# Tokenizer passages, next roots, key banks and spread router weights in a three-part transformer kernel

## The chip, the cores and the metric

The kernel runs on one core of a Trainium2 chip. The metric is the device time of one execution in microseconds (us), lower is better. A core has TensorE (PE in the profile, with its weight loads as PEld), VectorE (DVE), ScalarE (ACT), GpSimd (POOL) and SyncE (SP, SPq where it issues DMAs), each with its own instruction stream, and they wait for each other through semaphores.

## The reference

All data is float32. A tokenizer of four Fourier layers works on 128 images of 64x64 pixels with 32 channels:

```python
h = layer_norm(x @ fc0_w + fc0_b, ln0_g, ln0_b)
for i in range(4):
    x1 = spectral_conv(h, w1[i], w2[i])          # rfft2, 12x12 modes mixed over channels, irfft2
    x2 = einsum('bchw,oc->bohw', h, conv_w[i]) + conv_b[i]
    h = layer_norm(x1 + x2, ln_g[i], ln_b[i]);  h = gelu(h) if i < 3 else h
h = fc3(gelu(fc2(gelu(fc1(h)))))                 # one number per pixel
```

Its 64 rows of 64 numbers per image, with a class token ahead, are 65 tokens of width 64. Then come, both with a residual, a selective scan (projections, softplus, a linear recurrence over 65 tokens with 16 states) and a transformer block: causal attention with 4 heads and rotary positions, and a router that picks 2 of 8 gated experts (hidden 170) per token.

## The kernel before, in words

**Tokenizer.** Images are handled in 64 pairs. A layer is a *pass* over the pairs (`pe_mid`, `act_mid`, `dve_mid`; `*_first` lifts the pixels, `*_last` holds the head) and a *mix* over 12 rows of frequencies (`pe_mix`, `act_mix`, `dve_mix`). A pass reads activations from `act_scratch` and spectra from `spectrum_out`, and writes activations and `spectrum_in`; a mix reads `spectrum_in` as `sb_x_in`, multiplies by the mixing weights and writes `spectrum_out`. The mixing weights of a row are loaded (`w_raw`), centred on DVE (`dve_center`, L1041 and L1044), combined on PE by four matmuls (`pe_combine`, L978) and copied on DVE (`dve_mix`, L1055) before PE can use them (L1005). All loads and stores are issued by SP in program order. Two **passages** join these stages. At the *entry* of a mix SP loads two `w_raw` (L1190), then in `sp_layer` twelve small tensors (L1062 to L1075: the pointwise convolution's weight and bias, four quarters each of gain and shift, two rows broadcast), then the first `x_in` (L963). DVE's `dve_layer` waits for all of these, and prepares the convolution together with one PE matmul (L1091), then comes the first centring. At the *exit* SP waits for the last `spectrum_out` store and then loads `act_in` (L252) and `z_in` (L254) of the first pair.

**Block.** The 128 images are 16 groups of 8. The loop `windows` runs w from -1 to 16; in *round* w the engines work on the scan of group w+1, the attention of group w and the experts of group w-1, so rounds 1 to 14 hold all three. A round has a head (scan projections L1822 to L1824, router, queries and keys, the choice of the two experts in 21 small DVE steps, 16 exponentials `dA` on ACT) and 27 *slots* in which each engine does a piece of the scan, of the attention and of an expert in an order that is written out by slot numbers (`DRIVE_AT`, `SCAN_AT`, `READ_AT`, `OUT_AT`, `X2_AT` and others). Three slots belong to an expert: PE multiplies by `w1` (L1705), `w3` (L1710) and `w2` (L1718), ACT applies silu (L2009), DVE multiplies (L2165). The router's weight of expert x is spread over the partitions by a PE matmul with `pick` into bank 3 (`gate_cast`, L1691), from which DVE makes `ug` (L2161). After the slots come the norms of the next round: ACT squares, logs and exponentials (L1921, L1925), PE means, DVE Newton steps (L2062 to L2070), which end in `xn`, `xf` and `ue`. Early in a round SP stores the scan's rows (L1645) and issues 24 loads of 260 KB that spread them over the partitions (L1630), then waits until the old tokens are read (`h_read`, in slot `SKIP_AT`) and issues 32 loads of the next ones.

Of the kernel before, what the change touches and what calls it, by code (L numbers as in the profile page):

```python
# [101 lines left out]
def build_tokenizer(nc, io, place, h0, debug=None):  # L102
# [3 lines left out]
    with ExitStack() as ctx:  # L106
# [75 lines left out]
        layer_in = sem("layer_in")  # L182
        set_up = sem("set_up")
# [59 lines left out]
        def sp_load(e, P, p, n, first):  # L243
# [6 lines left out]

            at_least(e, h_ready, 8 * P + 4 * p - 4)
            e.dma_start(act_in[p][:, :], act_d[n]).then_inc(ld[p], 16)  # L252
            for i in range(2):
                e.dma_start(z_in[p][:, :].rearrange("q (g i m) -> q i g m", g=8, i=2)[:, i],  # L254
                            y_d[n * 2 + i].rearrange("q (g m) -> q g m", g=8)).then_inc(zl[p], 16)
# [716 lines left out]
        def pe_combine(e, m, p, layer):  # L972

            q, q0 = 2 * m + p, NY * layer
            e.wait_ge(w_cen_s, q0 + q + 1)
            for s in range(4):
                since(e, w_mix_s, 4 * q0, 4 * (q - 1) + s + 1)
                e.matmul(COMBINED[s][:, 0:NK * C], const("combine")[:, 128 * s:128 * s + 128], w_cen[p][:, :],  # L978
                         start=True, stop=True).then_inc(combined, 1)

        def pe_mix(e, m, p, layer, more):
# [13 lines left out]

            turn(0)
# [51 lines left out]
        def dve_mix(e, m, p, layer):  # L1048

            q, q0 = 2 * m + p, NY * layer  # L1050
            since(e, y_pe, 4 * q0, 4 * (q - 1))
            for s in range(4):
# [3 lines left out]
                              COMBINED[s][:, 0:NK * C].rearrange("r (k g c) -> r k g c", g=8, c=4)).then_inc(w_mix_s, 1)  # L1056


        def sp_layer(e, n, layer, norm):

            if layer is not None:
                e.dma_start(conv_raw[:, :], io["conv_w"][layer]).then_inc(layer_in, 16)  # L1062
                e.dma_start(bias_raw[:, :], io["conv_b"][layer].unsqueeze(1)).then_inc(layer_in, 16)
            g, b = norm
            for u in range(4):
                if layer is not None and u < 2:

                    e.wait_ge(st_a[u], 16 * halves * (layer + 1))
                elif layer is not None:

                    e.wait_ge(st_x[u - 2], 32 * halves * (layer + 1))
                e.dma_start(gain[32 * u:32 * u + 32, :], g.unsqueeze(1)).then_inc(layer_in, 16)
                e.dma_start(shift[32 * u:32 * u + 32, :], b.unsqueeze(1)).then_inc(layer_in, 16)
            e.dma_start(gain_row[:, :], g.partition_broadcast(128)).then_inc(layer_in, 16)
            e.dma_start(shift_row[:, :], b.partition_broadcast(128)).then_inc(layer_in, 16)  # L1075

        def dve_layer(e, n):
            e.wait_ge(layer_in, 160 + 192 * (n + 1))
# [4 lines left out]
            e.tensor_copy(conv_col[:, :], TP[:, 0:C]).then_inc(conv_set, 1)  # L1083
# [45 lines left out]
        def _(e):  # L1129
# [47 lines left out]
            def mix(layer):  # L1177
                for p in range(2):
                    sp_mix_load(e, 0, p, layer)
# [1159 lines left out]
```

## Time and profile before

| | |
|---|---|
| median of 3 runs | 7341.99 us (7340.01 to 7343.35) |
| profiled execution | 7339.24 us |
| its span, first to last instruction | 7337.5 us |
| PE, DVE, ACT, POOL busy | 90%, 63%, 60%, 51% |
| mean granted clock | 0.953 of full speed |
| issues of act_scratch, act_in | 256 each, 1024 KB |
| issues of blk_rows_b and blk_rows_bb | 128 each, 260 KB |

Shares are of the whole span. The tokenizer takes the first 5.78 ms, in the order pass, mix, pass and so on; in the slices of the profile the POOL row falls to 0 where the last pass ends. A mix is a short stretch between two passes. The block is the rest, and its full rounds repeat with a period that the start of L1951 gives: 6561.84, 6653.99 us.

### The profile page before, as it was taken

The page shows a single profiled execution, that of the slowest core. Times are in us where ns is not written, and L with a number is a line of the kernel's source. Part 1 is how long each engine was busy: PE and PEld are TensorE (multiplying, and loading weights), DVE is VectorE, ACT ScalarE, POOL GpSimd, SP SyncE. Part 2 cuts the span into 40 slices and gives each one's busy share as a digit, 9 for nine tenths or more (in the row PEclk, how much of TensorE's full clock was granted, in tenths as well). Part 3 has the DMA queues.
Part 4 walks back from the last instruction along what each step waited for, and adds up shares of the span by engine and source line. Part 5 has one row for each costly group of instructions (what it writes and reads, how often), then busy time and mean ns, then how long its engine had stood idle before and what let it go on. Part 6 is the DMA issues. An engine that isn't in the chain of part 4 may idle for free. (4 is left out here: it accounts for less than half of the span.)

```text
span 7337.5 us, 138677 instructions
## 1 busy us (share of the span) xinstructions
PE 6634.3 (90%) x43890; PEld 4056.0 (55%) x43890; DVE 4609.9 (63%) x7185; ACT 4417.8 (60%) x8385; POOL 3735.1 (51%) x1348
## 2 busy tenths in 40 slices
PE   8999799999799998899998899999999578888888
PEld 3444566666566665666665544444444255555555
DVE  8999477777477776577776333333333477777774
ACT  5666466766466766466765577777777434444443
POOL 8999278777178776277775244444444100000000
PEclk9999899999899999999999999999999788888888
DMA  2333455554455554555554311111111333333330
GB/s 98 112 110 113 168 164 165 166 170 158 167 169 165 167 169 150 175 169 165 166 170 146 126 47 53 48 47 47 54 47 47 104 81 74 74 74 74 74 74 3
DMA packets 597030, 835.12 MB, mean 114 GB/s; under 512 B 451944, under 2 KB 493032, under 8 KB 531304
## 3 DMA queue, kind: packets, MB, share of 16 engines
q1 hardware_dynamic: 596968, 834.34, 36.6%
q8 instruction: 33, 0.54, 0.0%
q14 instruction: 29, 0.24, 0.0%
HBM read 477.60 MB, written 356.58 MB: 114 GB/s over the span
## 5 line engine op out<-in xcount | busy, mean ns | idle before, releaser
L949 POOL TENSOR_TENSOR sb_rstd<-sb_var,sb_minus_half 128x16 f32<-128x16 f32 x1280 | 3689.7, 2899 | 2047.8 <-DVE sb_var L900 1019.6
L691 DVE TENSOR_TENSOR sb_unit<-H,sb_rstd 128x512 f32<-128x512 f32 x768 | 529.1, 689 | 684.0 <-POOL sb_rstd L949 545.9
L508 PE MATMUL H<-sb_conv_block,sb_act_in 128*128 128x128 f32 x6144 | 825.3, 283 | 35.4 <-DMA sb_act_in<-act_scratch 28.7
L508 PEld LDWEIGHTS H<-sb_conv_block,sb_act_in 128*128 128x128 f32 x6144 | 731.6, 192 | 150.1 <-issue 140.9
L613 ACT ACTIVATE sb_act_px<-sb_unit 128x512 f32<-128x512 f32 x768 | 484.0, 630 | 499.5 <-DVE sb_unit L697 499.5
L2295 POOL TENSOR_TENSOR blk_pos<-blk_pos,blk_mag 128x260 f32<-128x260 f32 x32 | 22.8, 734 | 1337.3 <-ACT blk_mag L1961 1337.3
L636 ACT ACTIVATE sb_act_out<-TC 128x512 f32<-128x512 f32 x768 | 447.7, 583 | 180.8 <-PE TC L523 180.8
L912 DVE COPY sb_act_out<-TC 128x512 f32<-128x512 f32 x256 | 177.0, 691 | 595.3 <-PE TC L758 595.3
L775 PE MATMUL M<-sb_dense,sb_fc_w 128*64 128x512 f32 x2048 | 521.7, 609 | 30.4 <-ACT sb_dense L858 25.4
L697 DVE TENSOR_TENSOR sb_unit<-sb_unit,sb_shift_row 128x512 f32<-128x512 f32 x768 | 531.4, 692 | 26.1
L694 DVE TENSOR_TENSOR sb_unit<-sb_unit,sb_gain_row 128x512 f32<-128x512 f32 x768 | 531.2, 692 | 26.2
L684 DVE TENSOR_REDUCE sb_var<-sb_square 128x16 f32<-128x528 f32 x768 | 501.1, 694 | 69.7 <-ACT sb_square L606 69.7
L523 PE MATMUL TC<-sb_table,sb_act_px 128*128 128x128 f32 x3072 | 485.0, 281 | 62.5 <-ACT sb_act_out L636 62.1
L858 ACT ACTIVATE sb_dense<-M,sb_fc_shifted 128x512 f32<-128x512 f32 x512 | 323.8, 683 | 291.3 <-PE H L767 291.3
L537 PE MATMUL TP<-sb_act_px,sb_table 128*52 128x256 f32 x3072 | 496.5, 402 | 0.0
L523 PEld LDWEIGHTS TC<-sb_table,sb_act_px 128*128 128x128 f32 x3072 | 333.4, 142 | 256.0 <-ACT sb_act_px L613 218.6
L606 ACT ACTIVATE sb_square<-H 128x512 f32<-128x512 f32 x768 | 417.0, 600 | 94.7 <-PE H L516 94.7
L2009 ACT ACTIVATE blk_silu<-bank 114x260 f32<-114x260 f32 x384 | 148.6, 387 | 524.0 <-PE bank L1710 523.8
L516 PE MATMUL H<-sb_v_sb,sb_table 52*128 52x512 f32 x1536 | 433.7, 641 | 0.0
L495 PEld LDWEIGHTS M<-sb_table,sb_z_in 96*52 96x52 f32 x6144 | 357.5, 128 | 113.3 <-issue 81.8
L495 PE MATMUL M<-sb_table,sb_z_in 96*52 96x128 f32 x6144 | 404.6, 274 | 0.0
L864 ACT ACTIVATE sb_dense<-M,sb_fc_bias 128x512 f32<-128x512 f32 x512 | 352.0, 688 | 85.0 <-PE M L775 60.2
(274 smaller groups left out, 12749.6 us busy)
## 6 DMA issues: line engine op xcount, KB each, us to landing
act_scratch<-sb_act_out SPq DMA_DIRECT2D x256, 1024.0 KB, 3.9
sb_act_in<-act_scratch SPq DMA_DIRECT2D x256, 1024.0 KB, 5.3
spectrum_in<-sb_f_sb SPq DMA_DIRECT2D x512, 78.0 KB, 1.8
sb_x_in<-spectrum_in SPq DMA_DIRECT2D x48, 832.0 KB, 4.4
spectrum_out<-sb_y_sb SPq DMA_DIRECT2D x48, 832.0 KB, 4.6
sb_z_in<-spectrum_out SPq DMA_DIRECT2D x512, 78.0 KB, 5.1
blk_rows_b<-scan_rows SPq DMA_DIRECT2D x128, 260.0 KB, 6.6
blk_rows_bb<-scan_rows SPq DMA_DIRECT2D x128, 260.0 KB, 7.5
```

Source lines behind the costliest of these rows:

```text
L495: mm = e.matmul(M[u][64 * t:64 * t + 52, 128 * g:128 * g + 128], z, gb[:, t], start=True, stop=True, skip_group_check=True)
L508: e.matmul(H[j][:, 128 * u:128 * u + 128], act_in[p][:, 128 * b:128 * b + 128], conv_block[:, :], start=(u == 0), stop=False, skip_group_c ...
L523: mm = e.transpose(TC[:, 128 * u:128 * u + 128], act_px[k % 2][:, 128 * u:128 * u + 128], const("ident"))
L537: mm = e.matmul(dst, const("f1"), src[:, :, 16 * h:16 * h + 16], start=True, stop=True, skip_group_check=True)
L613: e.activation(act_px[k % 2][:, :], unit[k % 2][:, :], gelu).then_inc(px_ready, 1)
L636: e.activation(act_out[q][:, 512 * k:512 * k + 512], TC[:, :], ACT.Copy).then_inc(act_ready, 1)
L684: e.tensor_reduce(var[j][:, :], square[j % 2][:, :].rearrange("p (y c) -> p y c", c=C + 1), AX.X, ALU.add).then_inc(var_ready, 1)
L691: e.tensor_tensor(rows, H[k][:, :].rearrange("p (y c) -> p y c", c=C), rstd[k][:, :].unsqueeze(2).to_broadcast([128, 16, C]), ALU.mult).th ...
L694: e.tensor_tensor(rows, rows, gain_row[:, :].unsqueeze(1).to_broadcast([128, 16, C]), ALU.mult).then_inc(scaled, 1)
L697: e.tensor_tensor(rows, rows, shift_row[:, :].unsqueeze(1).to_broadcast([128, 16, C]), ALU.add).then_inc(affine_ready, 1)
L775: mm = e.matmul(FC1[w][64 * v:64 * v + 64, :], fc2_w[:, :], dense1[2 * w + v][:, :], start=True, stop=True, skip_group_check=True)
L949: e.tensor_tensor(rstd[j][:, :], var[j][:, :], minus_half[:, :], ALU.pow).then_inc(rstd_ready, 1)
```

## The change

Five things are changed.

1. **Entry of a mix.** Convolution weight, bias and the first two `w_raw` of the next layer are loaded early in the pass before it (`sp_conv`, with a semaphore of its own). Gain and shift by quarters are only used by the head, and are loaded once at the start. When a pass ends, SP waits for its last spectrum stores, loads `x_in`, then the two rows and the first two `act_in`. PE and DVE prepare convolution and first mixing weights in the banks H, ahead of PE's waits for the pass's last copies; PE's first transposes of a mix wait for the fourth copy of the mixing weights. In the last layer the head's fold follows the combine on PE and the first centring on DVE.
2. **Exit of a mix.** SP loads only the spectra and then the next layer's four small tensors. At the very start SP issues four loads more ahead of the images.
3. **Roots.** Guesses and Newton steps of scan and experts for the next round move from the head of a round to slot 24 (ACT) and to the end of the slots (DVE), ahead of those of the attention. `MEAN_AT` is 22 (23), `H1_AT` 24 (25), the reload of ACT's table comes in slot 23 behind the experts' square.
4. **Keys** go to banks 1 and 2, where they wait for the reads of the scan's projections, and no longer for the queries' rotation in banks 5 and 6.
5. **Router's weights.** Only experts 0 and 1 are spread by PE; the first of these matmuls stands in slot 0 behind `w1`. Those of experts 2 to 7 go through device memory: one store of `gate_t` and, after a wait for it, two loads into `gate_w`. The skip term uses one matmul with `xs = xn + xf` (POOL), in slot 12 (9).

```diff
+        def sp_conv(e, layer):
+            e.dma_start(conv_raw[:, :], io["conv_w"][layer]).then_inc(conv_in, 16)
+            e.dma_start(bias_raw[:, :], io["conv_b"][layer].unsqueeze(1)).then_inc(conv_in, 16)
+            for p in range(2):
+                e.dma_start(w_raw[p][:, :], io["w_mix"][layer, p]).then_inc(w_in[p], 16)
...
             def layer_body(layer, last):
 
                 for p in range(2):
-                    e.dma_start(w_raw[p][:, :], io["w_mix"][layer, p]).then_inc(w_in[p], 16)
-
+                    e.wait_ge(st_x[p], 32 * halves * (layer + 1))
+                for p in range(2):
+                    sp_mix_load(e, 0, p, layer)
                 e.wait_ge(act_ready, 8 * halves * (layer + 1))
-                sp_layer(e, layer + 1, layer, (io["ln_g"][layer], io["ln_b"][layer]))
+                sp_rows(e, (io["ln_g"][layer], io["ln_b"][layer]))
+                for p in range(2):
+                    e.wait_ge(st_a[p], 16 * halves * (layer + 1))
+                    sp_load_act(e, halves * (layer + 1), p, p)
                 mix(layer)
...
             def body(layer, last):
-                e.wait_ge(h_ready, 8 * halves * (layer + 1))
-
                 e.wait_ge(unit_ready, 8 * halves * (layer + 1))
+                pe_layer(e, layer)
+                pe_combine(e, 0, 0, layer)
                 e.wait_ge(act_ready, 8 * halves * (layer + 1))
                 e.wait_ge(f2_ready, 2 * halves * (layer + 1))
-                pe_layer(e, layer)
...
+            def spread_gates(g):
+                wait(e, "gate_rows", g)
+                e.dma_start(gates_d[g].rearrange("i f -> (i f)").rearrange("(p t) -> p t", t=TOK),
+                            gate_t[:, :]).then_inc(gates_stored, 16)
+                e.wait_ge(gates_stored, 16 * (g + 1))
+                for i in range(2):
+                    e.dma_start(gate_w[D * i:D * i + D, :],
+                                gates_d[g, i, TOK * CAST:TOK * NE].partition_broadcast(D)).then_inc(gates_in, 16)
...
                     if isinstance(gs, int) and gs == 0:
                         e.dma_start(experts[:, :], io["expert_weights"]).then_inc(experts_in, 16)
+                    if moe:
+                        spread_gates(gx)
...
                     x = n // PARTS + (n > 0)
-                    wait(e, "gate_cast", g, x + 1)
-                    e.tensor_tensor(ug[x % 2][:, :], ue[:, :], B[3][:, 0:TOK], ALU.mult).then_inc(sig["ug"], 1)
+                    if x < CAST:
+                        wait(e, "gate_cast", g, x + 1)
+                        weight = B[3][:, 0:TOK]
+                    else:
+                        if x == CAST:
+                            e.wait_ge(gates_in, 32 * (g + 1))
+                        weight = gate_w[:, TOK * (x - CAST):TOK * (x - CAST) + TOK]
+                    e.tensor_tensor(ug[x % 2][:, :], ue[:, :], weight, ALU.mult).then_inc(sig["ug"], 1)
...
                     if n == MEAN_AT:
                         scan_square(w + 1, scan1)
+                    if n == X2_AT:
                         moe_square(w + 1, moe1)
+                        if moe:
+                            e.preload_act_table_set("natural_log_exp_and_others")
                     if n == H1_AT:
                         if attn:
                             wait(e, "residual", ga)
                         scan_result(w + 1, attn1)
+                    if n == VARIANCE_AT:
+                        guesses(w + 1, scan1, moe1)
                 attention_square(w + 1, attn1)
```

SP's stream in a full round. Before:

```order
L1645 DMA scan_rows<-blk_bc 128x260
L1630 DMA blk_rows_b<-scan_rows 64x1040 x2
L1630 DMA blk_rows_bb<-scan_rows 64x1040 x2
L1636 DMA out_dram<-blk_fin 65x8x64
...
L1630 DMA blk_rows_c<-scan_rows 64x1040 x8
L1626 DMA blk_h_in<-tokens 4x4x64 x32
```

With the change (twelve loads of `blk_rows_b` and `blk_rows_bb` are left out in both):

```order
L1674 DMA scan_rows<-blk_bc 128x260
L1648 DMA blk_rows_b<-scan_rows 64x1040 x2
L1648 DMA blk_rows_bb<-scan_rows 64x1040 x2
L1663 DMA out_dram<-blk_fin 65x8x64
...
L1648 DMA blk_rows_c<-scan_rows 64x1040 x8
L1654 DMA gate_rows<-blk_gate_t 16x260
L1658 DMA blk_gate_w<-gate_rows 64x1560 x2
L1644 DMA blk_h_in<-tokens 4x4x64 x32
```

The store and the two loads of the router's weights stand behind all 24 row loads and ahead of the token loads. DVE's stream in slots 3 and 4 of a full round, with the change:

```order
L2215 TENSOR_TENSOR blk_hid<-blk_silu,bank 114x260
L2135 TENSOR_TENSOR blk_rows_b<-blk_rows_b,blk_du 128x1040
L2139 TENSOR_TENSOR blk_rows_bb<-blk_rows_bb,blk_dub 128x1040
L2143 TENSOR_TENSOR blk_rows_b<-blk_rows_b,blk_rows_bb 128x1040
L2169 TENSOR_TENSOR blk_sc<-bank,blk_tables 65x260
L2211 TENSOR_TENSOR blk_ug<-blk_ue,blk_gate_w 128x260
L2215 TENSOR_TENSOR blk_hid<-blk_silu,bank 114x260
```

Nothing is reordered here; `blk_ug` of expert 2 now reads `blk_gate_w`, and waits for its two loads. PE's stream from the keys to slot 0, with the change:

```order
L1879 MATMUL bank<-blk_un,blk_weights 128x260
L1880 MATMUL bank<-blk_un,blk_wk_rot 128x260
L1884 MATMUL bank<-blk_tables,blk_lg 16x65 x4
L1731 MATMUL bank<-blk_res,blk_tables 128x260
L1736 MATMUL bank<-blk_ue,blk_experts 114x260
L1722 MATMUL bank<-blk_gate_t,blk_pick 128x260
L1745 MATMUL bank<-blk_ug,blk_experts 114x260
L1722 MATMUL bank<-blk_gate_t,blk_pick 128x260
```

Before, the first `pick` matmul stood ahead of the one of `blk_res`; the later ones, of experts 2 to 7, are gone.

## Rows read from the trace of the kernel before

**Rows 1.** Windows of round 6558.86 to 6651.02, core 0:
```profile
core 0: us, PE busy (x) PEld busy (x) DVE busy (x) ACT busy (x) POOL busy (x), PEclk, DMA share, GB/s
6582.50:6631.00 48.50, 44.70 (x197) 30.92 (x198) 47.80 (x60) 15.74 (x33) 0.00 (x0) 0.93 0.22 52
```
**Rows 2.** Timeline, entry of the second mix: start us, us, engine, instruction, [idle before <-releaser]
```profile
1846.35 1.63 PE L559 MATMUL M<-sb_f_sb,sb_table 128*48 128x416 f32 x4 [0.61 <-ACT sb_f_sb L623]
1848.57 0.79 SPq L264 DMA_DIRECT2D spectrum_in<-sb_f_sb  x2
...
1856.78 0.90 SPq L963 DMA_DIRECT2D sb_x_in<-spectrum_in  x2
1859.75 0.21 DVE L1079 COPY sb_conv_rep<-sb_conv_raw 32x128 f32<-32x128 f32 x1 [19.92 <-DMA sb_shift_row<-in_ln_b_dram]
1860.22 0.63 PE L1091 MATMUL TP<-sb_table,sb_conv_rep 32*128 32x32 f32 x2 [12.24 <-DVE sb_bias_cols L1081]
...
1868.13 1.08 PE L992 MATMUL H<-sb_table,sb_x_in 128*128 128x128 f32 x8
1868.33 0.88 DVE L1055 COPY sb_w_mix<-M 128x416 f32<-128x416 f32 x1 [0.33 <-PE M L978]
...
1869.51 0.48 PE L1005 MATMUL H<-sb_w_mix,sb_x_t 128*128 128x128 f32 x2 [0.30 <-ACT sb_x_t L1023]
```
**Rows 3.** Timeline, entry of the fourth mix:
```profile
3989.70 1.63 PE L559 MATMUL M<-sb_f_sb,sb_table 128*48 128x416 f32 x4 [0.60 <-ACT sb_f_sb L623]
...
4012.99 0.49 PE L1005 MATMUL H<-sb_w_mix,sb_x_t 128*128 128x128 f32 x2 [0.22 <-ACT sb_x_t L1023]
```
**Rows 4.** Timeline, exit of the second mix, and of the fourth (last row):
```profile
1970.28 0.35 SPq L252 DMA_DIRECT2D sb_act_in<-act_scratch  x1
1970.67 1.32 SPq L254 DMA_DIRECT2D sb_z_in<-spectrum_out  x2
...
1975.88 2.07 PE L508 MATMUL H<-sb_conv_block,sb_act_in 128*128 128x128 f32 x8 [9.73 <-DMA sb_act_in<-act_scratch]
1977.88 3.26 PE L495 MATMUL M<-sb_table,sb_z_in 96*52 96x128 f32 x32
...
4122.97 1.96 PE L730 MATMUL H<-sb_table,sb_z_in 96*52 96x128 f32 x16 [10.24 <-DMA sb_z_in<-spectrum_out]
```
**Rows 5.** Timeline, start of the program:
```profile
18.82 0.64 PE L294 MATMUL M<-sb_table,sb_image_in 128*96 128x128 f32 x2 [7.53 <-DMA sb_image_in<-in_x_dram]
```
**Rows 6.** DMA issues, last number us to landing, of 6580.0 to 6580.9, 6562.3, 6564.6:
```profile
blk_rows_c<-scan_rows SPq DMA_DIRECT2D x2, 260.0 KB, 13.0
scan_rows<-blk_bc SPq DMA_DIRECT2D x1, 130.0 KB, 2.2
blk_rows_b<-scan_rows SPq DMA_DIRECT2D x1, 260.0 KB, 3.6
```
**Rows 7.** Windows, while the row loads move, columns as in rows 1:
```profile
6566.00:6592.40 26.40, 20.63 (x71) 12.65 (x72) 18.63 (x46) 13.77 (x32) 1.51 (x3) 0.81 1.02 246
```
**Rows 8.** Timeline of that round, slots, columns as in rows 2:
```profile
6575.76 5.03 SPq L1630 DMA_DIRECT2D blk_rows_c<-scan_rows  x8
...
6586.80 0.41 DVE L2161 TENSOR_TENSOR blk_ug<-blk_ue,bank 128x260 f32<-128x260 f32 x1
...
6597.36 0.70 PE L1691 MATMUL bank<-blk_gate_t,blk_pick 16*128 16x260 f32 x2
...
6605.09 0.69 PE L1705 MATMUL bank<-blk_ue,blk_experts 128*114 128x260 f32 x2 [3.47 <-ACT blk_silu L2009]
...
6629.81 1.23 DVE L2113 TENSOR_TENSOR blk_rows_c<-blk_rows_c,blk_rows_b 128x1040 f32<-128x1040 f32 x1
```
**Rows 9.** Timeline of that round, from the last silu to the next projection:
```profile
6641.09 0.39 ACT L2009 ACTIVATE blk_silu<-bank 114x260 f32<-114x260 f32 x1 [3.12 <-PE bank L1710]
...
6647.81 0.43 DVE L2062 SCALAR_TENSOR_TENSOR blk_sn_y<-blk_sn_y 128x260 f32<-128x260 f32 x1 [5.87 <-ACT blk_sn_y L1925]
...
6651.02 1.21 PE L1822 MATMUL bank<-blk_xn,blk_w_delta 128*128 128x260 f32 x2 [3.46 <-DVE blk_xf L2247]
```

More of the change, by code:

```diff
@@ L974, in pe_combine @@
             q, q0 = 2 * m + p, NY * layer
+            banks = H if isinstance(m, int) and q == 0 else COMBINED
             e.wait_ge(w_cen_s, q0 + q + 1)
@@ L1050, in dve_mix @@
             q, q0 = 2 * m + p, NY * layer
+            banks = H if isinstance(m, int) and q == 0 else COMBINED
             since(e, y_pe, 4 * q0, 4 * (q - 1))
@@ L1142, in _, with one_pass @@
             e.dma_start(fc3_bias[:, :], io["fc3_b"].partition_broadcast(128)).then_inc(param_in, 16)
-            sp_layer(e, 0, None, (io["ln0_g"], io["ln0_b"]))
-            def one_pass(first, last, start):
+            for u in range(4):
+                e.dma_start(gain[32 * u:32 * u + 32, :], io["ln_g"][LAYERS - 1].unsqueeze(1)).then_inc(param_in, 16)
+                e.dma_start(shift[32 * u:32 * u + 32, :], io["ln_b"][LAYERS - 1].unsqueeze(1)).then_inc(param_in, 16)
+            sp_rows(e, (io["ln0_g"], io["ln0_b"]))
+            sp_conv(e, 0)
+            def one_pass(first, last, start, layer=None):
                 base = start
@@ L1642, in window @@
                     store(gx - 1)
+                if moe and not scan:
+                    spread_gates(gx)
                 if scan:
@@ L1732, in scan_slot @@
                         wait(e, "v_copied", attn)
-                    e.matmul(B[7][:, 0:TOK], wskip[:, :], xn[:, :], start=True, stop=False, skip_group_check=True)
-                    e.matmul(B[7][:, 0:TOK], wskip[:, :], xf[:, :], start=False, stop=False, skip_group_check=True)
+                    wait(e, "both", g)
+                    e.matmul(B[7][:, 0:TOK], wskip[:, :], xs[:, :], start=True, stop=False, skip_group_check=True)
                     e.matmul(B[7][:, 0:TOK], const("ident"), h_in[:, :], start=False, stop=False,
@@ L1938, in window, with before @@
                     guess(moe_n, "x")
+            def before(w, scan, attn, moe):
+                scan_square(w, scan)
+                guesses(w, scan, moe)
+            def window(w, scan, attn, moe, scan1, attn1, moe1):
+                gs, ga, gx = w + 1, w, w - 1
+                old = moe and not (isinstance(gx, int) and gx == 0)
                 if attn:
@@ L2215, in gate_steps, with roots @@
                 return shifted, probabilities, first, second
-            def window(w, scan, attn, moe, scan1, attn1, moe1):
-                gs, ga, gx = w + 1, w, w - 1
-                shifted, probabilities, first, second = gate_steps(gx)
+            def roots(w, scan, moe):
+                gs, gx = w + 1, w - 1
                 if scan:
@@ L2247, in window, with before @@
                     e.tensor_copy(by_token(xf[:, :]), by_token(xn[:, :])[:, :, ::-1]).then_inc(sig["flipped"], 1)
+            def before(w, scan, attn, moe):
+                roots(w, scan, moe)
+            def window(w, scan, attn, moe, scan1, attn1, moe1):
+                gs, ga, gx = w + 1, w, w - 1
+                shifted, probabilities, first, second = gate_steps(gx)
                 if attn:
@@ L2283, in window @@
                         expert_slot(gx, n)
-            windows(e.Fori, lambda *at: None, window)
+                roots(w + 1, scan1, moe1)
+            windows(e.Fori, before, window)
         @block.gpsimd
@@ L2298, in window @@
                         e.tensor_tensor(dst[:, :], pos[k][:, :], src[:, :], ALU.mult).then_inc(sig["du"], 1)
+                    e.tensor_tensor(xs[:, :], xn[:, :], xf[:, :], ALU.add).then_inc(sig["both"], 1)
             windows(e.Fori, lambda *at: None, window)
```

112 lines of the change are left out of this document (57 added, 55 removed).

## The prediction

> **What bounds the kernel now.** I read the page's slices for the stages, then timelines of the places that the change touches, then windows and DMA issues for what ends the waits there. Inside the passes nothing is changed; only their joints are, and the block.
>
> The *entry* of a mix is a chain of waits with idle engines. In the second one PE ends the pass at 1847.98 (1846.35 + 1.63); SP issues the last spectrum stores until 1849.36 and then 14 loads before `x_in` at 1856.78; DVE stands 19.92 us, the last of them for `shift_row`, the convolution's matmul comes at 1860.22, the last copy of the mixing weights ends at 1869.21, and the first product starts at 1869.51 [rows 2]. The *exit* is a DMA round trip: after the wait for the stored spectra `act_in` is issued at 1970.28 and PE starts 5.6 us later, although only `z_in`, issued right behind, depends on the mix [rows 4].
>
> In a full round of the block (92.16 us; it starts with L1822 at 6558.86 and the next at 6651.02 [rows 9]) three things bind in turn. From 6582.5 to 6631.0 DVE is busy for 47.80 of 48.50 us [rows 1]: its wide scan and attention steps set the pace, though PE looks almost as full (44.70 us). From 6631.0 on PE works off its backlog until the last silu at 6641.09, and the rest is a chain of small steps: table load, squares, logs, Newton steps from 6647.81, then the projections at 6651.02 [rows 9]. The DMA queue is the fourth: from 6566.0 to 6592.4 its 16 engines are busy all the time (share 1.02) at 246 GB/s [rows 7], and a row load issued at 6580.3 lands 13.0 us later, against 3.6 us for the first one [rows 6]. Before, nobody waits for this.
>
> All sums are against the profiled execution of 7339.24 us, which lies 2.75 us under the median of 7341.99.
>
> **Entries.** The chain from the convolution's matmul to the last weight copy took 1869.21 - 1860.22 = 9.0 us and stays as it is, but now starts when PE ends the pass: 1847.98 + 9.0 = 1857.0. The first transposes now wait for this; the product follows 1.4 us behind them (1868.13 to 1869.51 [rows 2]), at 1858.4. That is 11.1 us earlier. `x_in` doesn't hold it: the stores issued by 1849.36 land after some 2 us (2.2 for the larger row store [rows 6]), so `x_in` is issued near 1851.5. I bound its landing by rows 4, where 1 MB issued at 1970.28 lets PE start 5.6 us later: at most 1857.1. PE may come out of this chain, which now has one more pause of a microsecond, at half clock; I take off 0.5. Three entries give 3 x 10.6 = 31.8. In the fourth the fold now stands behind the combine, so DVE's four copies can't overlap the four matmuls (3 us), and fold and second centring add another 1.5: 4012.99 - 3991.33 = 21.7 us between pass and product [rows 3] become 14.5 (10.4 + 3 + 1.5, less 0.4), a gain of 7.2; I take 6.7. **Entries: -38.5.** SP also loads `act_in` (2 MB) there ahead of the third `w_raw`; at the 0.4 MB/us of that load this delays `w_raw` to about 1863, 1 us before its centring would make the second product late. I cost it at nothing; without that cover it is 1 to 2 us an entry.
>
> **Exits.** `z_in` is issued at once, two by 1971.6. They land, as the stores did, in 2 to 3 us (I take 2.6), at 1974.2, against PE's 1977.88 for the same step [rows 4]; the convolution's first step is done earlier in PE's idle time. PE again starts slowly: less 0.6, so 3 x 3.1 = 9.3; the fourth 4122.97 to about 4120.9, 2.0. **-11.** Bounds: 0 if `z_in` takes its old time, 14 at best. The four small loads behind `z_in` lie in time in which SP waits for the pass.
>
> **Start.** Four more issues at 0.4 to 0.5 us (0.79 us for two [rows 2]) stand ahead of the images, for which PE waited until 18.82 [rows 5]: **+2**.
>
> **A full round of the block.** *Router's weights.* Their store is issued behind the last of 24 row loads, at 6580.8 (6575.76 + 5.03 [rows 8]). The queue is served in the order of issue: landing times grow from 3.6 to 13.0 us as the backlog does [rows 6]. So the 16 KB store moves when the row loads end, 6592.4 [rows 7], and has landed at 6593.4. Only then are the two loads issued, from 6593.5: 2 x 399 KB are 3.2 us at 246 GB/s, the rest of a landing is 3.6 less 1.1 us of data = 2.5 [rows 6]. They land at **6599.2**. DVE wants them in slot 4, for `ug` of expert 2, at 6586.80 [rows 8]. It then stands, and with it all that is queued behind: `hid`, masks, both softmax shifts, the second drive; PE waits for `hid` one slot later. This happens inside the stretch that DVE bounds, so it is lost in full: **+12.4**. The projections' start fixes the row loads, so head gains don't shorten it, except that PE's shorter pause may keep its clock at the upper level and bring the row store 1.3 us forward; at even chances -0.7. PE restarts at half clock after standing still, but DVE has the shift and the drive (6 us) to do meanwhile: +0.7.
>
> By the Trainium skill (DMA: Bandwidth & Descriptors, section "Latency and other measured facts") the access latency of device memory, the main part of a DMA's fixed cost, grows from 0.2 to 2 us under load. The row store's 2.2 us was taken on an idle queue; by the page the store behind 24 loads would land up to 1 us later, and the block's sum would be 14 us higher.
>
> *Casts and skip.* Six `pick` matmuls (0.63 us from start to start, 0.70 each [rows 8]) and one of the skip's leave PE, and the skip moves into the 3.47 us for which PE stood before slot 12's `w1` [rows 8]. While DVE bounds this is worth nothing; it lets PE enter the tail without backlog. There I follow DVE: after READ 3 (6629.81 + 1.23 [rows 8]) PE still needs `wo` 1.8, the centring 0.4, the last scan product 1.8 and two slots of three matmuls, 0.44 us each, which puts the last silu at 6637.1 instead of 6641.09: **-4.0** (2.3 if only the three late casts count, 5.3 if nothing else holds PE).
>
> *Roots.* The scan's guess now stands ahead of the attention's square. After the silu: square 0.3, table 1.3, `h1` 0.3, two logs and one exponential 1.2 bring DVE's first Newton step 3.5 us behind it instead of 6.7 (6641.09 to 6647.81 [rows 9]): **-3.2**; the 3.2 us of Newton steps stay.
>
> *Keys, first cast.* The keys no longer wait for the rotation, but DVE's 21 choice steps end later than either, so nothing; the first cast behind `w1` saves 1.2 us in slot 0, which DVE's stand swallows: nothing. xs is 0.7 us of an idle POOL.
>
> Sum per round: 12.4 - 0.7 + 0.7 - 4.0 - 3.2 = **+5.2**, times 14 = **+73**. Rounds -1, 0, 15 and 16 have no row loads ahead of router weights: -0.5, -3.5, -6, -6 by the same terms, **-16**.
>
> **Total:** 7339.2 - 38.5 - 11 + 2 + 73 - 16 = 7348.7; with 2.75 for the median, **7351**. So some 65 us are won and more is given back in fourteen stalls.
>
> **The rivals.** *(A) Slower.* The same stall, but PE's half clock after it costs DVE more (masks and `hid` come late in slots 5 to 7), the store takes its landing time under load, and the tail gains only the late casts: 5.2 + 1 + 0.7 + 1.7 = 8.6 at most, I take 8 per round: 7351 + 14 x 2.8 = 7390. It decides from 5.6 us a round on, where the sum passes 0.2% above before. For it: the clock's mean is 0.93 already in this stretch [rows 1]. Against: READ and scan steps need no PE.
> *(B) Half in time.* The small store passes the queued loads and lands at 6583; the loads, issued at once, are still behind the rows, and land at 6596.8: 2.4 us less, 7317.
> *(C) No stall.* Store and loads are served beside the row loads, and `gate_w` is there at 6586.8. Then the head's 1.2 us count as well: -(4.0 + 3.2 + 1.2) = -8.4 a round, 7339.2 - 63.5 - 118 + 2.75 = 7160. Against B and C stand the landing times of rows 6.
> By the Trainium skill (same page, "Queues, rings and completion order") each DMA engine consumes a ring's descriptors in order, and SP has one ring on each of the 16; by that rule neither B nor C can happen, and the trace agrees (13.0 us).
> *(D)* That a part doesn't act: the entries' gain is bounded by rows 2 between 7 and 12 us each, so it can't turn the sum.
>
> **Chances.** Forecast 55%, A 23%, B 12%, C 10%. 0.2% (15 us) is about what a measurement can tell from no change: 7327 to 7357. The forecast case, 7351 give or take 15, has 3 below, 32 inside, 20 above; A is 23 above; B 10 below and 2 inside; C 10 below: faster 0.23, same 0.34, slower 0.43. The range leaves out C and the end of A: 7300 to 7400. The forecast case alone is 7330 to 7375.
>
> **What would show it.** Entry: from PE's end of a pass to the first product 10.5 us (21.5 before). Exit: PE's first spectrum step 3.5 us behind the first `z_in` issue. Round: `ug` of expert 2 released by the DMA `gate_w` after 10 to 13 us, with PE's clock falling there; DVE's first Newton step 3.5 us behind the last silu; period near 97.4 us. The prediction is wrong if DVE doesn't wait in slot 4, or if DVE stops being the bound behind the stall.

## The result, and the profile after

The changed kernel takes 7438.84 us (median of 4 runs, 7435.08 to 7440.22) against 7341.00 us for the one before; the ratio is 1.0132, 95% interval 1.0116 to 1.0148. It is 98 us slower; forecast were 7351 and a range to 7400.

| | before | after |
|---|---|---|
| profiled execution, its span | 7339.24, 7337.5 | 7440.22, 7438.4 |
| PE, DVE, ACT, POOL busy | 90, 63, 60, 51% | 89, 62, 59, 50% |
| mean granted clock | 0.953 | 0.942 |
| first `bc` of the block | 5784.42 | 5751.23 |
| mean period of the full rounds | 92.13 | 102.41 |
| last `bc` to the end of the span | 222.7 | 227.0 |

The starts of the ACT instruction that writes `bc` (one in each of rounds -1 to 14) split the 100.9 us: the tokenizer won 33.2, rounds -1 and 0 won 3.9, the 13 periods between the 14 full rounds lost 133.7, and the stretch from the last `bc` on lost 4.3. This last stretch still holds round 14, which by itself lost some 10.3; rounds 15 and 16 thus won 6.0.

The chain that ended last, on the page of after (share of the span by engine, then by line):

```profile
PE 8%; DVE 4%; DMA 4%; SPq 3%; issue 2%; ACT 1%; DVEq 0%; ACTq 0%
SPq L1648 3%; DMA gate_rows<-blk_gate_t 3%; PE bank L1745 2%; PE bank L1736 2%; PE bank L1776 1%; PE bank L1753 1%; DMA blk_gate_w<-gate_rows 1%; DVE blk_rows_b L2135 1%; DVE blk_rows_bb L2139 1%; PE bank L1810 1%; DVE blk_hid L2215 1%; SPq L1644 0%; DVE blk_sm L2185 0%; DMA scan_rows<-blk_bc 0%; DVE blk_rows_b L2151 0%
```

Three of its entries are new and are one path: SP issuing 24 row loads, the store of `gate_t` behind them, and the loads of `gate_w`. The waits of DVE in 5880 to 7311 us (total, times, longest):

```profile
DVE blk_ug L2211 <- DMA blk_gate_w<-gate_rows: 163.7, 14, 13.1
DVE blk_hid L2215 <- ACT blk_silu L2049: 151.0, 93, 3.4
DVE blk_ug L2211 <- PE bank L1722: 67.6, 28, 2.5
```

So each full round waits once, 11.7 us on the mean. One such round of after (its `bc` is at 6597.01), engine by engine in one timeline; columns as in [rows 2]:

```profile
6594.89 0.68 PE L1857 MATMUL bank<-blk_xn,blk_w_delta 128*128 128x260 f32 x2 [1.56 <-DVE blk_xf L2296]
...
6607.46 0.60 PE L1884 MATMUL bank<-blk_tables,blk_lg 65*16 65x65 f32 x4 [5.83 <-DVE blk_lg L2262]
...
6611.08 5.03 SPq L1648 DMA_DIRECT2D blk_rows_c<-scan_rows  x8
...
6616.30 0.45 SPq L1654 DMA_DIRECT2D gate_rows<-blk_gate_t  x1
...
6629.07 1.15 SPq L1658 DMA_DIRECT2D blk_gate_w<-gate_rows  x2
...
6634.88 0.43 DVE L2211 TENSOR_TENSOR blk_ug<-blk_ue,blk_gate_w 128x260 f32<-128x260 f32 x1 [10.60 <-DMA blk_gate_w<-gate_rows]
...
6661.89 0.69 PE L1745 MATMUL bank<-blk_ug,blk_experts 128*114 128x260 f32 x2 [2.74 <-DVE blk_hid L2215]
...
6678.76 1.24 DVE L2157 TENSOR_TENSOR blk_rows_c<-blk_rows_c,blk_rows_b 128x1040 f32<-128x1040 f32 x1
...
6690.04 0.39 ACT L2049 ACTIVATE blk_silu<-bank 114x260 f32<-114x260 f32 x1 [2.13 <-PE bank L1745]
...
6693.51 0.43 DVE L2105 SCALAR_TENSOR_TENSOR blk_sn_y<-blk_sn_y 128x260 f32<-128x260 f32 x1 [2.63 <-ACT blk_sn_y L1954]
...
6696.72 0.68 PE L1857 MATMUL bank<-blk_xn,blk_w_delta 128*128 128x260 f32 x2 [1.56 <-DVE blk_xf L2296]
```

The store's data lands 12.6 us after its issue (13.3 on the mean of rounds 1 to 13), the two loads are issued at once, and DVE goes on 5.8 us behind their issue. From the last READ (6678.76) to the last silu (6690.04) it is 11.28 us, to the hundredth what [rows 8, 9] have (6629.81 to 6641.09). This distance is no measure of how late PE is: in both kernels the READ itself waits for PE, through the silu and the `hid` ahead of it. In after:

```profile
6678.00 0.39 ACT L2049 ACTIVATE blk_silu<-bank 114x260 f32<-114x260 f32 x1 [0.66 <-PE bank L1745]
6678.42 0.42 DVE L2215 TENSOR_TENSOR blk_hid<-blk_silu,bank 114x260 f32<-114x260 f32 x1
```

`hid` starts 0.03 us behind this silu's end, and the READ 0.34 us behind the start of `hid`; before, the three starts (6629.05, 6629.47, 6629.81) lie alike. If PE is later still, the READ moves with it, and the delay shows in the table's line that ends at the last READ. From that silu to the first Newton step it is 3.47 us instead of 6.72. The same round cut by five marks, means over rounds 1 to 13:

| | before | after | after less before | forecast |
|---|---|---|---|---|
| `bc` to `ug` of expert 2 | 24.93 | 38.35 | +13.4 | +11.7 |
| to the last READ | 43.02 | 44.30 | +1.3 | +0.7 |
| to the last silu | 11.28 | 11.11 | -0.2 | -4.0 |
| to the first Newton step | 6.72 | 3.47 | -3.25 | -3.2 |
| to the next `bc` | 6.19 | 5.18 | -1.0 | 0 |
| period | 92.13 | 102.41 | +10.3 | +5.2 |

In the tokenizer, the entry of the second mix in after:

```profile
1844.08 0.63 PE L1099 MATMUL H<-sb_table,sb_conv_rep 32*128 32x32 f32 x2
...
1854.23 0.49 PE L1017 MATMUL H<-sb_w_mix,sb_x_t 128*128 128x128 f32 x2 [0.22 <-ACT sb_x_t L1035]
...
1865.32 2.08 PE L1017 MATMUL H<-sb_w_mix,sb_x_t 128*128 128x128 f32 x8 [3.09 <-DVE sb_w_mix L1068]
```

and its DMA issues from 1840 to 1856 (last number us to landing):

```profile
sb_act_in<-act_scratch SPq DMA_DIRECT2D x2, 1024.0 KB, 9.8
sb_x_in<-spectrum_in SPq DMA_DIRECT2D x2, 832.0 KB, 5.4
sb_w_raw<-in_w_mix_dram SPq DMA_DIRECT2D x1, 208.0 KB, 10.4
```

From the pass's end to the first product it is now 10.1 us instead of 21.5. But the third `w_raw`, queued behind 2 MB of `act_in`, lands 10.4 us after its issue, PE stands 3.09 us for it and does the next 8 matmuls in 2.08 us, where the same line takes 1.06 to 1.16 at full clock. From first to last product the four mixes take 104.2, 99.9, 99.7 and 99.2 us instead of 96.8, 96.3, 96.9 and 99.3: 13.7 us of what the entries win are lost inside the mixes of this execution (in the trace of e1, with the same tokenizer, its four mixes lose 8.3). The exit of the second mix:

```profile
1958.50 2.69 SPq L263 DMA_DIRECT2D sb_z_in<-spectrum_out  x4
...
1962.43 0.89 PE L504 MATMUL M<-sb_table,sb_z_in 96*52 96x128 f32 x6 [6.15 <-DMA sb_z_in<-spectrum_out]
```

Last product to first spectrum step takes 8.3 us, before it took 12.1. Not all of this is kept: from its first spectrum step to its end the pass behind the first mix takes 944.9 us (before 941.4), the next two 943.0 and 943.2 (941.5, 941.6), 6.7 us in all. No run separates what lengthens them.

### The profile page after: what moved, and what is told of

Same layout as the page of the kernel before. It is cut to its first block and busy times, and to the rows that moved or that the text cites. A ratio compares the mean times of both kernels' runs of the same rounds, so it can differ in the third digit from the quotient of the medians.

```text
span 7438.4 us, 138339 instructions
## 1 busy us (share of the span) xinstructions
PE 6615.1 (89%) x43666; PEld 4044.8 (54%) x43666; DVE 4617.5 (62%) x7185; ACT 4421.1 (59%) x8385; POOL 3748.4 (50%) x1364
## 5 line engine op out<-in xcount | busy, mean ns | idle before, releaser
L706 DVE TENSOR_TENSOR sb_unit<-sb_unit,sb_shift_row 128x512 f32<-128x512 f32 x768 | 531.4, 692 | 26.1
L1745 PE MATMUL bank<-blk_ug,blk_experts 128*114 128x260 f32 x768 | 284.1, 457 | 205.7 <-DVE blk_hid L2215 196.3
```

The source lines that it names most:

```text
L706: e.tensor_tensor(rows, rows, shift_row[:, :].unsqueeze(1).to_broadcast([128, 16, C]), ALU.add).then_inc(affine_ready, 1)
```

## The experiments

Each ran against the kernel before on the same chip (7338.9 to 7342.7 there). "Period" is the mean of the 13 full rounds, "end" the stretch from the last `bc` on.

| | us | ratio, 95% | first `bc` | period | end |
|---|---|---|---|---|---|
| e1 gates early | 7264.1 | 0.9896 (0.9880-0.9913) | 5746.7 | 90.11 | 208.9 |
| e2 casts on PE | 7289.1 | 0.9928 (0.9912-0.9945) | 5744.6 | 91.31 | 226.3 |
| e3 tokenizer only | 7303.0 | 0.9949 (0.9933-0.9966) | 5746.6 | 92.11 | 222.7 |
| e4 act_in late | 7425.4 | 1.0118 (1.0101-1.0135) | 5736.9 | 101.88 | 224.7 |
| e5 keys back | 7257.2 | 0.9890 (0.9873-0.9906) | 5746.0 | 89.75 | 209.0 |
| e6 head filled | 7234.9 | 0.9856 (0.9839-0.9872) | 5750.4 | 88.37 | 211.5 |
| e7 slots overfilled | 7365.5 | 1.0036 (1.0023-1.0048) | 5748.0 | 95.78 | 240.4 |
| e8 roots only | 7292.8 | 0.9939 (0.9922-0.9955) | 5778.7 | 88.98 | 220.8 |
| e9 six casts left out | 7280.1 | 0.9919 (0.9902-0.9935) | 5784.6 | 88.79 | 206.3 |
| e10 head and slots filled | 7189.5 | 0.9794 (0.9777-0.9810) | 5740.7 | 85.35 | 207.9 |
| e11 parts 1 to 3 | 7246.3 | 0.9873 (0.9856-0.9889) | 5735.6 | 88.99 | 220.3 |
| e12 parts 1 to 3, filled | 7242.9 | 0.9870 (0.9853-0.9886) | 5734.1 | 88.99 | 220.1 |

**e1: the router's weights behind 8 of the 24 row loads.**

```diff
                     for k in range(1, CHUNKS):
+                        if moe and k == 2:
+                            spread_gates(gx)
                         spread(gs, rows_b, 0, k, b_in)
...
-                    if moe:
-                        spread_gates(gx)
```

> The changed kernel, but SP issues the store of gate_t and the two loads of gate_w behind the first 8 of the 24 row loads, not behind all. In the changed kernel DVE waits 163.7 us in 14 waits for gate_w. Theory Q (the wait is the queue's backlog of row loads, and it is lost in full): at the time of this store, 14 us behind the projections, the first 8 row loads (2.1 MB) have about been moved, so the store lands in 2 to 3 us instead of 12.6, the loads in 5, and ug of expert 2 finds its data: all but a few of the 164 us come back, 7275 (7260 to 7300). Rival R1 (with the stall gone another wait takes its place, PE restarting late or the row loads that now stand behind the gates' wait coming late at the drives of slots 8 and 13): less than 7 us a round, above 7340. Rival R2 (the tail's 4 us a round of the prediction were only hidden by PE's half clock after the stall): 7275 - 56 = 7220.

7264: theory Q. The DMA issues of one of its rounds (6243 to 6300):

```profile
blk_gate_w<-gate_rows SPq DMA_DIRECT2D x2, 390.0 KB, 4.6
...
gate_rows<-blk_gate_t SPq DMA_DIRECT2D x1, 16.2 KB, 2.7
```

The store lands in 2.7 us instead of 12.6, the median of the two loads is 4.6 us in both kernels, no wait for `gate_w` is left, and the period falls by 12.3 us. The stall was the place in the queue and nothing else. But 90.11 is only 2.0 below the period before, although the roots alone are 3.25: something else in the block still loses. Seven of the thirteen periods are 88.8 to 89.3 us, six 91.0 to 91.6.

**e2: all casts on PE** (`CAST = NE`, no DMAs for them).

> The changed kernel with all eight of the router's weights spread by PE's pick matmuls and none by DMA; entries, exits, roots, keys and the skip's place stay. Theory Q: no stall, and the six casts lie beside DVE's work, so the time is that of e1 within 10 us: 7275. If the casts hold PE in the tail (two of them stand behind slot 15, 0.63 us each, the late three 1.9): 7275 + 14 x 1.3 = 7293 to 7302. If they had been worth the 4.0 us of the prediction's tail term: 7331.

7289, 25 us above e1: 1.2 us a full round (16 us) and 17 us in the stretch behind the last `bc`, of which rounds 15 and 16 have no scan and so less DVE work beside the casts. Neither the 7275 nor the 7331 of the expectation is met, and its theory of casts that hold PE in the tail isn't shown either: the tail is 11.28 us in e2 as in e1, 0.4 of the 1.2 us lie between `ug` of expert 2 and the last READ, and 0.8 between the Newton step and `bc` (5.80 for 4.96), a step that takes 6.2 us, with the projections at half clock, in eight of e2's thirteen rounds and in none of e1's. The spread weights are worth something once they don't stall, mostly in the end rounds.

**e3: parts 1 and 2 alone**, on the block of before.

> The kernel before with parts 1 and 2 of the change alone (entries and exits of the mixes), its block as before. By the two traces the first bc of the block is 33.2 us earlier with the change: 7341 - 33 = 7308. If part of what the block loses came from the tokenizer's new order (SP's queue, the loads at the start) it would be above 7320; if the mixes' lost 14 us were due to something else in the program than these two parts, 7294.

7303 (expected 7308), first `bc` 37.9 us earlier, block unchanged to 0.1 us: the block's loss is the block's own. (The first `bc` of kernels with this same tokenizer differs by up to 7 us between profiled executions.)

**e4: `act_in` behind the tenth row of the mix.**

```diff
                     for p in range(2):
                         sp_mix_load(e, m + 1, p, layer)
                         sp_mix_store(e, m, p, layer)
+            for p in range(2):
+                e.wait_ge(st_a[p], 16 * halves * (layer + 1))
+                sp_load_act(e, halves * (layer + 1), p, p)
```

> The changed kernel with the first two act_in of a pass (2 MB) issued by SP behind the tenth row of the mix instead of ahead of its third w_raw. In the changed kernel the mixes' products run 104.2, 99.9, 99.7 and 99.2 us from first to last against 96.8, 96.3, 96.9 and 99.3 before, and the third w_raw lands 10.6 us after its issue. Theory W (the 2 MB ahead of the third w_raw delay it, DVE centres it 4 us late, PE stands 3 to 4 us and then runs at half clock): the wait before the third row's product falls from 3.1 and 4.2 us to 0.6, the first three mixes get back 7, 3.5 and 3 us: 7425. Rival: row three is late because products start earlier while w_raw is issued no earlier, or the later act_in collides with the last rows' stores: no change, 7436 to 7441.

7425.4 against 7438.8. The line of `w_raw` in the first mix, issue to landing (min, median, max), says in the changed kernel

```profile
DMA to landing us min/median/max: 4.0/4.4/10.6
```

and in e4

```profile
DMA to landing us min/median/max: 4.0/4.4/4.9
```

The first three mixes take 96.0, 96.0 and 97.7 us between first and last product, near the 96.8, 96.3 and 96.9 before the change; the fourth takes 102.4, 3.1 more than in after, and why stays open. Theory W. How much it is worth, more traces say better than one pair: the first `bc` comes at 5744.6 to 5751.2 in the seven with the early `act_in` (after, e1, e2, e3, e5, e6, e7) and at 5734.1 to 5740.7 in the four with the late one (e4, e10, e11, e12), 11 us on the mean.

**e5: keys back in banks 5 and 6, on e1.**

> e1 (7264) with the keys back in banks 5 and 6, where they wait for the queries' rotation, as before the change. In e1 ug of expert 2 comes 26.2 to 27.2 us behind bc, before the change 24.95, though nothing waits for a DMA there. Theory K (with the keys moved ahead PE stands 5.8 to 6.6 us, not 1 us, before it turns the router's weights, and so runs the first slots at half clock; DVE waits for it there): with the keys back ug of expert 2 comes near bc + 25, 1.3 to 2.2 us a round are won, 7242 (7233 to 7250). Rival: the late ug comes from the first pick matmul that now stands behind w1, and the keys are neutral: 7264 within 8.

7257 and 7264 have overlapping intervals, and `ug` of expert 2 still comes 26.1 us behind `bc` in most rounds. Theory K fails: within this noise the keys are neutral, and the late `ug` has another cause. e8 shows it.

**e8: the roots alone, on the kernel before.**

> The kernel before with part 3 alone (guesses and Newton steps of scan and experts at the end of the slots, the squares, the reload of ACT's table and the h1 step where the change has them). The prediction's term is -3.2 us a round: 7342.6 - 14 x 3.2 - 6 for the shorter rounds = 7292. In the changed kernel the traces show 3.25 us from last silu to first Newton step, and 1.4 us more from there to bc in the rounds in which PE's projections run at full clock, which they did in no round before: 7342.6 - 14 x 4.6 - 8 = 7270. If the half clock moves from the projections to the slots behind (PE pauses less in the tail, as long as before in the head): 7285 to 7292.

7292.8, the prediction's own term. The silu-to-Newton step falls from 6.72 to 3.47 us, Newton step to `bc` from 6.19 to 4.80 (in all rounds but the last), since the projections now run at full clock, and `ug` of expert 2 comes at `bc` + 26.19 instead of 24.96: the half clock has moved behind the head. Of the 1.4 us gained by it 1.2 are given back in the same round. This is 1.2 us of the loss of e1, without any of parts 4 and 5. The other 1.1 us by which e1's mean period is longer (90.11 for 88.98) are its six long rounds, in which PE is at half clock for 5 to 8 us behind slot 14's `w3`, in the short ones for 3.4; why a round is long is not shown.

**e6: matmuls of no use in the head's pause, on e1.**

```diff
+                if scan and attn and moe:
+                    for _ in range(18):
+                        e.matmul(B[0][:, 0:TOK], w_delta[:, :], xn[:, :], start=True, stop=True)
                 if moe:
                     wait(e, "gate", gx)
```

> e1 with 18 added matmuls (w_delta times xn into bank 0, results unused, some 0.22 us each at full clock, 4 us in all) on PE between the keys and the turning of the router's weights, where PE otherwise stands 5.8 to 6.6 us. Theory C (the granted clock falls because PE stands, and what is done behind the pause pays for it): slots 0 to 3 run at full clock, ug of expert 2 comes at bc + 25 or earlier, 1.3 us or more a round: 7236 (7225 to 7250). Rival B (the half clock comes round whatever PE does, and only moves): 7264 within 8, the half clock then shows in another stretch. If the added work comes late and delays the turning: above 7270.

7234.9. The 11 us behind the turn of the router's weights, columns as in [rows 1], in after (e1 has 25 matmuls at 0.50 there too)

```profile
6607.45:6618.45 11.00, 10.39 (x25) 5.84 (x26) 3.65 (x9) 5.21 (x11) 0.00 (x0) 0.50 1.02 246
```

and in e6:

```profile
6694.00:6705.00 11.00, 9.78 (x40) 6.26 (x40) 8.00 (x16) 3.14 (x9) 0.00 (x0) 1.00 0.84 187
```

40 matmuls at clock 1.00 instead of 25 at 0.50. `ug` of expert 2 comes at 23.4, 2.8 us earlier than in e1. Some of it is given back: in eleven of thirteen rounds the slots up to the last READ take 44.6 to 45.8 us instead of 43.1. Both C and B have a part in it: in these rounds the half clock lies behind slot 14's `w3`.

**e7: the same in slots 12 and 14, oversized.** In place of 0.22 us a call takes 0.44: a matmul call on 260 columns is two instructions (x2 in its rows, 0.44 us from one call to the next at full clock). With 8 and 12 calls the pauses of 2.2 and 3.3 us got 3.8 and 6.5 us of work.

> e1 with added matmuls without use (pick times gate_t into bank 3, 0.22 us each at full clock): 8 ahead of the wait of slot 12's w1, for which PE stands 2.2 us, and 12 ahead of the wait of slot 14's w3, for which it stands 3.3 us. In e1, in the changed kernel and before alike the last silu comes 11.28 us behind the last READ's start, with two pick matmuls fewer on the way. Theory C (the two matmuls' 1.26 us are given back by half clock between 15 and 10 us ahead of the last READ, which follows the pauses): the stretch runs at full clock, and 1.4 us a round are won: 7244 (7236 to 7252). Rival D (DVE sets this stretch through the hid steps that w3 waits for, PE's clock is of no matter): 7264 within 6. Rival B (half clock only moves): 7264, with another stretch slow.

7365.5, 49.6 us from `ug` of expert 2 to the last READ in twelve of thirteen rounds: a fault of sizing, which says nothing for C. It says something against its plain form, though. Two windows of one round, up to the end of the second filling and behind it:

```profile
6207.00:6222.00 15.00, 15.00 (x70) 11.82 (x69) 14.83 (x16) 5.36 (x9) 0.00 (x0) 0.96 0.03 7
6222.00:6232.00 10.00, 10.00 (x32) 6.75 (x31) 6.08 (x8) 1.55 (x4) 0.00 (x0) 0.55 0.01 2
```

Here the clock fell behind 15 us in which PE never stood; 10 of them were `pick` matmuls of 16 rows.

**e9: six casts left out, on e8.** This is the test of the tail.

> e8 (7292.8, period 88.77 in twelve of its thirteen full rounds) with the six pick matmuls of experts 2 to 7 left out and nothing in their place, so that these experts take the weight of expert 1: what part 5 takes from PE, without its DMAs. Theory T of the prediction (PE enters the tail without backlog, 4.0 us a round): 84.8 a round, 7237. Theory U (from slot 14's w3, which waits for DVE, PE works without a pause to the last silu; only the two or three casts behind it count, 0.63 us each): 87.3, 7272. Theory V (that gain too is given back, because PE's half clock then falls into this stretch, as the changed kernel's rounds show between 15 and 10 us ahead of the last READ): 88.8 on the mean, 7293 within 8, PE's clock lower behind slot 14 than in e8.

The period is 88.79 against 88.98: six matmul calls less a round and nothing for it in a full round (the 13 us of the total are the end rounds, 206.3 against 220.8, which none of the three theories had: 7280.1 lies between U's 7272 and V's 7293, and the period decides). Windows from 17 to 10 us and from 10 to 0 us ahead of the last READ, in e8

```profile
6406.74:6413.74 7.00, 6.92 (x37) 4.96 (x37) 6.90 (x8) 1.93 (x5) 0.00 (x0) 1.00 0.00 0
6413.74:6423.74 10.00, 10.00 (x58) 7.24 (x57) 9.90 (x13) 3.56 (x10) 0.00 (x0) 1.00 0.00 0
```

and in e9:

```profile
6412.90:6419.90 7.00, 6.86 (x29) 5.23 (x30) 6.89 (x8) 1.54 (x4) 0.00 (x0) 0.76 0.00 0
6419.90:6429.90 10.00, 10.00 (x63) 7.74 (x61) 9.88 (x13) 3.94 (x11) 0.00 (x0) 1.00 0.00 0
```

PE is busy without a gap in both. With the casts gone it gets through 29 matmuls instead of 37 in the first window, at 0.76 of full clock, and the last silu again comes 11.28 us behind the last READ. Theory V. The traces of the seven kernels without the late casts and not overfilled (after, e1, e4, e5, e6, e9, e10) have 91 full rounds. In 70 of them a half clock stretch lies behind slot 14's `w3`, and the tail takes 11.28 us; in the other 21 none does, and it takes 10.19.

**e10: pauses of head and slots filled to size**, `act_in` late, gates early: 14 calls in the head, 3, 4 and 6 in slots 9, 12 and 14, all with 128 rows.

> Gates early (e1) and act_in behind the tenth row of a mix (e4), with added matmuls without use on PE (w_delta times xn, all 128 rows; 0.44 us each, which e6 and e7 showed, not 0.22): 14 ahead of the turn of the router's weights, 3, 4 and 6 ahead of the waits of 1.8, 2.2 and 3.3 us in slots 9, 12 and 14. e7 had twice as much in slots 12 and 14 as the pauses hold, 10 us against 5.5, and lost 6.5 us a round. Theory C (the clock falls because PE stands): full clock in all slots, periods of 86.0 or less: e6 less 13 for act_in less 14 x 2.2 for the slots = 7191. Rival B (the half clock comes whatever PE does, and e6's gain is one of place): it falls in another stretch, periods near 88: 7221 or above.

7189.5, where theory C said 7191, and 2.1% faster than before. The same two windows in e10:

```profile
6347.66:6354.66 7.00, 6.64 (x36) 5.24 (x37) 6.89 (x8) 2.16 (x6) 0.00 (x0) 1.00 0.03 7
6354.66:6364.66 10.00, 9.90 (x58) 7.36 (x57) 10.00 (x13) 3.87 (x11) 0.00 (x0) 1.00 0.00 0
```

Full clock in both, and now the last silu comes 10.19 us behind the last READ, not 11.28: this is what two late casts are worth in the tail when the clock doesn't take it back there. But Newton step to `bc` is 6.19 again, in each of the 21 rounds with a tail of 10.19: the projections, the only stretch left at half clock, take 1.4 us more, so that even here tail and projections together win nothing (16.38 for 16.08 us). Of the 4.8 us by which e10's period is shorter than e1's, 3.9 are won from `bc` to `ug` of expert 2 and 1.0 from there to the last READ.

**e11 and e12: parts 1 to 3 without 4 and 5**, `act_in` late; e12 fills the pause ahead of the keys with 6 calls.

> The kernel before with parts 1 to 3 (entries, exits, roots), act_in behind the tenth row, and without parts 4 and 5 (keys in banks 5 and 6, eight casts on PE, skip in slot 9 by two matmuls). If the parts add up: 7341 - 38 (e3) - 13 (e4) - 46 (e8) = 7244. If the moved skip, the first cast behind w1 or the keys are worth something, e2 less 13 = 7276 shows them as a loss: above 7265 here they were a gain.

> e11 with 6 added matmuls without use (2.6 us) on PE ahead of the keys' wait for the rotation, where PE stands 3.1 us in the head. Theory C: the first slots run at full clock, ug of expert 2 comes 1.2 us or more earlier a round (26.2 to 25.0 or less behind bc): e11 - 17. Rival B: e11 within 8.

e11: 7246, the parts add up (7244). The other sum of its expectation, e2 less 13, is 7276: e2 has what e11 leaves out of parts 4 and 5 (the keys' banks, the first cast behind `w1`, the skip in slot 12), and with it its period is 91.31 us, not 88.99. With all casts on PE these three lose 30 us; e5 found the keys neutral in e1, and no run separates the other two. Parts 1 to 3 with the late `act_in` are also the fastest of these kernels without added matmuls. e12 misses: the period stays at 88.99. The filled pause keeps PE at full clock for 3 us more, but behind it stand pauses of 1.6, 1.9 and 0.8 us, the first slots are at half clock as before, and the next half clock stretch is 3.4 us longer (10.2 for 6.8). One of four neighbouring pauses filled bought nothing here, where e6 filled the one long pause of its head.

## Why the prediction was wrong

**Right.** *Start* +2 (PE's first matmul at 20.81 against 18.82). *Entries:* 12.4, 11.4 and 11.5 us (forecast 10.6 each); the fourth takes 14.4 us from pass to product, as worked out (14.5). *Exits:* 3.7, 3.8 and 3.7 us (3.1), the fourth 0.8 (2.0). *Stall:* it is there in each full round, and in the round shown the store's landing took the forecast 12.6 us and the loads 5.8 (5.7). By the Trainium skill (DMA: Bandwidth & Descriptors, section "Latency and other measured facts") the access latency of device memory grows from 0.2 to 2 us under high load; the prediction's estimate from it was a landing up to 1 us later. The trace shows nothing of it: the store lands 0.2 us behind the last row load in each round. Rivals B and C are out: the store didn't pass the row loads. *Roots:* -3.25 (-3.2), and e8 confirms the term by itself.

**Wrong, 53 us: the tail, "-4.0: it lets PE enter the tail without backlog".** The step took the work that PE has left when the last READ starts as if the removed casts had put PE ahead by then. The `w3` of slot 14 is released by DVE's `hid` before and after alike (it starts 0.06 us behind it in both), and from there PE works without a gap up to the last silu, so only casts behind that point could count: two, worth 1.1 us of tail together (e10, and two rounds of after, 10.19 for 11.28). The prediction had the smaller figure as a side remark and still took the larger. And even the 1.1 us don't arrive: they are returned by the clock, ahead of the READ (e9, 0.76 for 1.00) or in the projections (e10). Measured -0.2 a round, 14 times 3.8 us missing.

**Wrong, 18 us: the landing, 10 us, and the clock, "+0.7", 8 us.** DVE's wait of 11.7 us is the forecast 12.4 less 0.7, but that is luck. When the loads land is set by the queue, which starts behind `bc`, so what a round loses there is 38.35 - 24.93 = 13.4 us, whenever DVE arrives. It arrives 1.7 us late, because PE's first slots run at half clock (26.6 us behind `bc`, as in e1), and this lateness is swallowed by the stall. The gain ahead of `bc`, forecast at 0.7, is 1.0: the projections run at full clock, as in e8, where nothing stalls. Together 12.4 instead of 11.7. The row that was mis-sized is the end of the row loads: the prediction took it from one round of before, in which the last of them lands 31.7 us behind `bc`, the earliest of thirteen (mean 32.7), and so had the gate loads at `bc` + 37.4; they land at 36.9 to 39.3, 38.3 on the mean. And from `ug` of expert 2 to the last READ the restart was given 0.7 us and takes 1.3: in eleven of thirteen rounds the half clock lies behind slot 14's `w3`.

**Wrong, 14 us in the tokenizer: "I cost it at nothing", the third `w_raw`.** The bound of 1 to 2 us an entry was too small as well: the first three mixes lose 7, 4 and 3 us in after. The prediction had the load land 15 us behind the pass's end, with 2 MB passing at 0.4 MB/us; `x_in`'s 1.7 MB, issued from 1847.06, were still ahead of them, and the load issued at 1850.77 landed at 1861.2, 17 us behind. e4 takes it away. The sum of the tokenizer closes only with two more items: the passes take 5.6 us longer (6.7 behind the mixes, less about 1 in the first and the last), a term that the prediction left out, and entries and exits win 5.0 more than forecast. 13.7 + 5.6 - 5.0 = 14.3.

**Wrong, 6 us: the end rounds,** -16 forecast, -3.9 (rounds -1 and 0) and -6.0 (15 and 16) measured.

53 + 18 + 14 + 6 are the 91 us between 7348.7 and 7440.2. Rival A had the direction, but it too had a gain of 2.3 us a round in the tail. With the term at nothing, 5.2 + 4.0 would have given 7351 + 56 = 7407: the chance of A was too low, for the reason that the term's lower bound (the clock takes it all) wasn't among its cases.

## What to carry to other kernels

A stall that a DMA's landing ends is costed from several rounds, not from one: here the earliest of thirteen was read. A term for work that is taken off an engine needs the row in which that engine last waits ahead of the end: only what is removed behind that row can count, and for TensorE it counts only if the clock stays. A small transfer that someone waits for goes ahead of the bulk loads of its queue, 12 us a round here for moving one call; the same holds for a load that a new, earlier start makes urgent (`w_raw` behind `act_in`). A wait's length is not its cost when what comes before it has also moved. When the clock's rows change place between two kernels, add up the whole round before a gain in one stretch is booked.

## What the runs showed of the hardware

In this kernel PE's granted clock takes back work that is removed, and gives back work that is added: six matmul calls less leave the period at 88.8 us (e8, e9), 27 calls more, sized to the pauses, bring it from 90.1 to 85.4 (e10 against e1). Half clock (1.2 of 2.4 GHz) was seen behind pauses of 1.8 to 6.6 us. By the Trainium skill (TensorE: Matmul & The Clock Gate, section "HAM oscillation — how this bites in real kernels") a PE that stands between bursts of matmuls starts each burst throttled; the first slots of after (clock 0.50 behind 5.83 us) and of e6 (1.00 with the pause filled) agree. e7's fall of the clock behind 15 us without a pause is not explained by pauses, and its cause stays open: no run separates the kind of its added matmuls from their number.

From the third full round on those of before, e3 and e10 are alike to 0.05 us, but e1, e5, e6 and the changed kernel switch between several periods (88.8 to 91.6 us in e1) with the same instructions: they differ in where the half clock falls. A single round read from such a kernel can be off its mean by 1.5 us (e1) and up to 3.6 (e5).
